# Experts' rows normalised after their gather, with the row statistics carried in slot order and the output copy issued later

## The diff under test

`row_d` holds `base` alone. The pass of ScalarE that made `h` for all nodes, and its stores, are gone. Reciprocal deviation and shift of each row go through the slot matmuls beside node and probability (128 columns instead of 64), half of that operand now being made by VectorE. ScalarE normalises the gathered rows of an expert, part by part, from one half of the buffer `hb` into the other. The output copy is one DMA, issued by SyncE once the rows of experts 0 and 1 have landed; the weights of expert 1 are issued at the start of `experts`. ScalarE clears `hb` in place of GpSimd, and its tables for the square root and the exponential are loaded ahead. In `experts` the transposes for the next expert stand in the middle of the second matmul group.

The diff, without the lists of semaphore names:

```diff
         var = sb("var2", [TT, NT])
-        nmr = sb("nmr", [TT, NT])
+        rs = sb("rstd_nmr", [TT, NT, 2])
...
         drop = sb("rt_drop", [TT, NT])
-        prb = sb("rt_prb", [TT, NT])
-        node1 = sb("rt_node1", [TT, NT])
+        nv = sb("node_prb", [TT, NT, 2])
         iota_s = sb("iota_s", [TT, 128])
         iota_t = sb("iota_t", [TT, EX * ST])
-        free = 4 * ST * D
-        in_place = m.words[0:TT, free:free + NT * 128].rearrange("p (t s) -> p t s", t=NT)
-        in_part = sb("in_part", [TT, NT, 2, EX * ST])
-        hit = m.words[0:TT, free + NT * 128:free + NT * (128 + EX * ST)].rearrange("p (t s) -> p t s", t=NT)
+        free = m.q3.rearrange("p t a d -> p (t a d)").bitcast(F32)
+        in_place = free[:, 0:NT * 128].rearrange("p (t s) -> p t s", t=NT)
+        in_part = free[:, NT * 128:NT * 256].rearrange("p (t v s) -> p t v s", t=NT, v=4)
+        hit = free[:, NT * 256:NT * (256 + EX * ST)].rearrange("p (t s) -> p t s", t=NT)
...
         rows_d = m.row_d.rearrange("(t p) d -> p t d", p=TT)
-        out_d = out.rearrange("(t p) d -> p t d", p=TT)
...
-
-        def h_stored(eng, g):
-            eng.wait_ge(S.h_made, LG * (g + 1))
-            eng.dma_start(rows_d[:, group(g), 0:D], m.h[:, group(g), :]).then_inc(S.row_stored, 16)
...
-                expert_weights(sp, m, io, 1, 1)
+                expert_weights(sp, m, io, 0, 0)
                 for g in range(NT // LG):
                     sp.wait_ge(S.x2_made, LG * (g + 1))
-                    sp.dma_start(rows_d[:, group(g), D:2 * D], m.base[:, group(g), :]).then_inc(S.row_stored, 16)
-                for g in (0, 2, 4):
-                    h_stored(sp, g)
+                    sp.dma_start(rows_d[:, group(g), :], m.base[:, group(g), :]).then_inc(S.row_stored, 16)
...
-                for hb in m.hb:
-                    pool.memset(hb[:, :, :], 0.0).then_inc(S.hb_made, 1)
...
                 pool.iota(iota_x[:, :], pattern=[[1, EX]], base=EX, channel_multiplier=0, allow_small_or_imprecise_dtypes=True).then_inc(S.rt_const, 1)
-                pool.iota(node1[:, :], pattern=[[TT, NT]], base=1, channel_multiplier=1, allow_small_or_imprecise_dtypes=True).then_inc(S.rt_const, 1)
+                pool.iota(nv[:, :, 0], pattern=[[TT, NT]], base=1, channel_multiplier=1, allow_small_or_imprecise_dtypes=True).then_inc(S.rt_const, 1)
...
-                pool.wait_ge(S.prb_made, 1)
+                pool.wait_ge(S.nmr_made, 1)
...
-                    pool.tensor_tensor(in_part[:, r, 0, :], hit[:, r, :], spread(node1[:, r], 2, EX * ST), ALU.mult)
-                    pool.tensor_tensor(in_part[:, r, 1, :], hit[:, r, :], spread(prb[:, r], 2, EX * ST), ALU.mult).then_inc(S.parts_known, 1)
-                pool.wait_ge(S.hb_made, 2)
+                    pool.tensor_tensor(in_part[:, r, 2:4, :], spread(hit[:, r, :], 2, 2), spread(rs[:, r, :], 3, EX * ST), ALU.mult).then_inc(S.parts_known, 1)
...
                 dve.wait_ge(S.std2_made, 1)
-                st.link(dve.reciprocal(var[:, :], var[:, :]))
-                dve.scalar_tensor_tensor(out=nmr[:, :], in0=mean[:, :], scalar=-1.0, in1=var[:, :], op0=ALU.mult, op1=ALU.mult).then_inc(S.nmr_made, 1)
+                st.link(dve.reciprocal(rs[:, :, 0], var[:, :]))
+                dve.scalar_tensor_tensor(out=rs[:, :, 1], in0=mean[:, :], scalar=-1.0, in1=rs[:, :, 0], op0=ALU.mult, op1=ALU.mult).then_inc(S.nmr_made, 1)
                 dve.wait_ge(S.gate_sum, NT)
-                st.link(dve.tensor_tensor(L[:, :, :], L[:, :, :], spread(var[:, :], 2, EX), ALU.mult))
+                st.link(dve.tensor_tensor(L[:, :, :], L[:, :, :], spread(rs[:, :, 0], 2, EX), ALU.mult))
...
                 st.link(dve.tensor_reduce(e1[:, :], pr[:, :, :], X, ALU.add))
-                dve.reciprocal(prb[:, :], e1[:, :]).then_inc(S.prb_made, 1)
+                st.link(dve.reciprocal(nv[:, :, 1], e1[:, :]))
...
+                    dve.wait_ge(S.hits_made, g + 1)
+                    dve.tensor_tensor(in_part[:, r, 0:2, :], spread(hit[:, r, :], 2, 2), spread(nv[:, r, :], 3, EX * ST), ALU.mult)
                     dve.tensor_tensor(in_place[:, r, :], spread(iota_s[:, :], 1, LG), spread(place[:, r], 2, 128), ALU.is_equal).then_inc(S.places_known, 1)
                 dve.wait_ge(S.slots_filled, 1)
-                st.then(dve.tensor_copy(m.prb_s[:, :], ps[:, EX * ST:2 * EX * ST]))
+                st.then(dve.tensor_copy(m.slot_v[:, :, :], ps[:, EX * ST:4 * EX * ST].rearrange("p (v s) -> p v s", v=3)))
...
-                def out_stored(g):
-                    act.wait_ge(S.x2_made, LG * (g + 1))
-                    act.dma_start(out_d[:, group(g), :], m.base[:, group(g), :]).then_inc(S.out_stored, 16)
-
-                expert_weights(act, m, io, 0, 0)
-                act.activation(warm[:, 0:1], m.one_col[0:1, :], ACT.Sqrt)
...
-                    if t % LG == 2 and t > LG:
-                        out_stored(t // LG - 1)
+                    if t == NT - 3:
+                        act.activation(warm[:, 0:1], m.one_col[0:1, :], ACT.Sqrt)
+                    if 4 <= t < 4 + 2 * ST:
+                        i = t - 4
+                        act.activation(m.hb[i // ST][:, i % ST, D:2 * D], m.one_col[:, :].to_broadcast([128, D]), ACT.Copy, scale=0.0).then_inc(S.hb_made, 1)
                 act.wait_ge(S.var2_made, 1)
                 act.activation(var[:, :], var[:, :], ACT.Sqrt).then_inc(S.std2_made, 1)
-                out_stored(NT // LG - 1)
-                act.wait_ge(S.nmr_made, 1)
-                for t in range(NT):
-                    act.activation(m.h[:, t, :], m.base[:, t, :], ACT.Identity, bias=nmr[:, t:t + 1], scale=var[:, t:t + 1]).then_inc(S.h_made, 1)
-                    if t % LG == 0 and t // LG in (2, 4):
-                        h_stored(act, t // LG - 1)
+                act.activation(warm[:, 1:2], m.one_col[0:1, :], ACT.Exp)
                 act.wait_ge(S.l_shifted, 1)
                 act.activation(pr[:, :, :], pr[:, :, :], ACT.Exp).then_inc(S.l_exp, 1)
+                act.wait_ge(S.hb_made, 2 * ST)
...
                         pe.wait_ge(S.parts_known, t // LG + 1)
-                    last = pe.matmul(ps[:, 0:2 * EX * ST], in_place[:, t, :], flat(in_part[:, t, :, :]), start=(t == 0), stop=(t == NT - 1))
+                    last = pe.matmul(ps[:, 0:4 * EX * ST], in_place[:, t, :], flat(in_part[:, t, :, :]), start=(t == 0), stop=(t == NT - 1))
...
             def _(sp):
+                expert_weights(sp, m, io, 1, 1)
+                for i in range(2 * MT):
+                    sp.wait_ge(S.ex_rows[i], 16)
+                sp.dma_start(out.rearrange("(t p) d -> p t d", p=TT), m.base[:, :, :]).then_inc(S.out_stored, 16)
...
+                def normal(e, par, k, i):
+
+                    act.wait_ge(S.ex_rows[par * MT + i], 16 * (k + 1))
+                    rows = slice(0, sizes[i])
+                    nmr, rstd = (at(m.slot_v[:, v, :].rearrange("p (e i) -> p e i", i=MT), e)[rows, i:i + 1] for v in (2, 1))
+                    act.activation(hb[par][rows, i, 0:D], hb[par][rows, i, D:2 * D], ACT.Identity, bias=nmr, scale=rstd).then_inc(S.hn_made, 1)
+
...
+                for i in range(MT):
+                    normal(0, 0, 0, i)
...
+                    ends = isinstance(e, int) and e == EX - 1
...
-                    if not (isinstance(e, int) and e == EX - 1):
+                    if not ends:
+                        for i in range(MT):
+                            normal(e + 1, 1 - par, k + par, i)
...
                     for i in range(MT):
-                        pool.indirect_dma_start(hb[par][0:sizes[i], i, :], None, m.row_d, node_of(e, i),
-                                                bounds_check=N - 1, oob_is_err=False).then_inc(S.ex_rows[par], 16)
+                        pool.indirect_dma_start(hb[par][0:sizes[i], i, D:2 * D], None, m.row_d, node_of(e, i),
+                                                bounds_check=N - 1, oob_is_err=False).then_inc(S.ex_rows[par * MT + i], 16)
...
                                                 bounds_check=N - 1, oob_is_err=False).then_inc(S.y_stored, 16)
-                pool.wait_ge(S.row_stored, 32 * (NT // LG))
+                pool.wait_ge(S.row_stored, 16 * (NT // LG))
                 rows_of(0, 0)
                 rows_of(1, 1)
-                pool.wait_ge(S.out_stored, 16 * (NT // LG))
+                pool.wait_ge(S.out_stored, 16)
...
                         dve.sem_inc(S.down_read, 1)
-                        st.link(dve.tensor_scalar(v, v, m.prb_s[rows, MT * e + i:MT * e + i + 1], None, ALU.mult))
+                        st.link(dve.tensor_scalar(v, v, m.slot_v[rows, 0, MT * e + i:MT * e + i + 1], None, ALU.mult))
...
                         st.link(dve.copy_predicated(l, f, v))
-                        if i == 0:
-                            dve.wait_ge(S.ex_rows[par], 16 * MT * (e // 2 + 1))
+                        dve.wait_ge(S.ex_rows[par * MT + i], 16 * (e // 2 + 1))
...
```

(25 more changed lines are left out.)

## The program it belongs to

```python
h = layernorm(x)                                   # per row: (x - mean) / sqrt(var + eps)
probs = softmax(h @ gate_w + gate_b)               # 8 experts, top 1
idx = argmax(probs); prb = probs[idx]
pos = (cumsum(one_hot, axis=0) * one_hot).sum(-1) - 1
kept = pos < 489                                   # capacity of an expert
buf[idx, pos] = h                                  # (8, 489, 256)
hmid = relu(buf @ w1 + b1)                         # (8, 489, 1024)
ybuf = hmid @ w2 + b2                              # (8, 489, 256)
y = nan_to_num(ybuf[idx, pos] * (prb * kept))
return x + y
```

## The kernel as it stood

| what | value |
|---|---|
| median of 3 runs | 1354.12 us (1352.72 to 1365.86) |
| the profiled execution: its time, its span | 1353.75 us, 1351.9 us |
| busy PE / DVE / ACT / POOL | 968.1 / 873.1 / 472.5 / 687.9 us |
| mean granted TensorE clock | 0.824 |
| 1054 to 1083 us: granted clock, DMA rate | 0.50, 120 GB/s |
| 1083 to 1111 us: granted clock, DMA rate | 0.50, 97 GB/s |
| 1111 to 1126 us: granted clock, DMA rate | 0.80, 34 GB/s |
| 1144 to 1175 us (31.00 us, one expert): PE busy, granted clock | 30.93 us, 1.00 |

### One profiled run, no edit

The page is one execution under the profiler, slowest core; times in us unless marked ns, Lnnn a source line. Parts: engine busy times, 40 slices in busy tenths (PEclk is TensorE's granted clock), DMA queues, the critical chain, the costliest instruction groups (busy, mean ns, idle before and its releaser), DMA issues. The chain is left out here.

```text
span 1351.9 us, 18430 instructions
## 1 busy us (share of the span) xinstructions
PE 968.1 (72%) x4059; PEld 661.7 (49%) x4060; DVE 873.1 (65%) x1756; ACT 472.5 (35%) x1296; POOL 687.9 (51%) x1050
## 2 busy tenths in 40 slices
PE   5889656666577766766757666676767149999996
PEld 3455533444455544544535444454545136667664
DVE  4878638777687776777867777767867223334443
ACT  3555334433333433333433334333432312221120
POOL 2434454567766767666777776667310041322231
PEclk9989767777887777877787877777779559999998
DMA  4343550465666555555565555555224331433320
GB/s 142 103 99 89 148 150 29 118 168 147 172 162 163 156 144 154 163 137 141 142 159 152 153 135 133 144 135 154 78 86 147 120 101 45 149 111 104 107 97 7
DMA packets 83484, 170.46 MB, mean 126 GB/s; under 512 B 15830, under 2 KB 50444, under 8 KB 83445
## 3 DMA queue, kind: packets, MB, share of 16 engines
q0 software_dynamic: 39488, 113.13, 31.6%
q1 hardware_dynamic: 36187, 48.72, 11.3%
q10 hardware_dynamic: 7770, 8.16, 1.9%
HBM read 166.03 MB, written 20.85 MB: 138 GB/s over the span
## 5 line engine op out<-in xcount | busy, mean ns | idle before, releaser
L965 POOL DMA_INDIRECT slot<-kv_d,idx x408 | 423.6, 1038 | 224.9 <-DVE at_pv L1074 157.7
L1207 PE MATMUL at_pa<-at_pv,at_hot 128*125 128x264 f32 x880 | 300.4, 487 | 164.2 <-issue 104.6
L1207 PEld LDWEIGHTS at_pa<-at_pv,at_hot 128*125 128x125 f32 x880 | 192.4, 236 | 245.8 <-issue 157.1
L1197 PE MATMUL at_pq<-q,at_hotT 125*128 x1320 | 197.9, 315 | 10.9 <-POOL at_sign L951 7.2
L1058 DVE TENSOR_TENSOR at_prod<-at_pq,slot 128x1024 f32<-128x1024 f32 x110 | 133.9, 1218 | 55.4 <-DMA slot<-kv_d,idx 21.5
L1197 PEld LDWEIGHTS at_pq<-q,at_hotT 125*128 125x128 bf16 x1320 | 143.4, 112 | 51.5 <-issue 16.7
L996 ACT ACTIVATE at_hot<-at_habs,one_col 128x500 f32<-128x500 f32 x110 | 78.3, 712 | 196.2 <-PE at_pa L1207 90.4
L1074 DVE TENSOR_TENSOR at_pv<-slot,at_pp 128x1056 f32<-128x1056 f32 x110 | 136.8, 1244 | 10.9 <-issue 5.4
L1088 DVE TENSOR_TENSOR agg<-agg,at_pa 125x264 f32 x220 | 92.7, 421 | 74.1 <-remote 55.4
L992 ACT ACTIVATE at_habs<-iota_w,nloc_e 128x125 f32<-128x125 f32 x440 | 138.0, 384 | 3.4
L1065 DVE TENSOR_REDUCE at_sc<-at_prod 128x32 f32<-128x1024 f32 x110 | 133.4, 1213 | 2.0
(11 more groups left out here) (315 smaller groups left out, 1276.4 us busy)
## 6 DMA issues: line engine op xcount, KB each, us to landing
slot<-in_w SPq DMA_DIRECT2D x14, 1024.0 KB
locrow<-loc_d SPq DMA_DIRECT2D x28, 500.0 KB
slot<-kv_d,idx POOLq DMA_INDIRECT x408
kv_d<-vst SPq DMA_DIRECT2D x25, 128.9 KB
base<-in_x SPq DMA_DIRECT2D x5, 625.0 KB
kv_d<-kst SPq DMA_DIRECT2D x25, 125.0 KB
row_d<-base SPq DMA_DIRECT2D x5, 625.0 KB
out<-base ACTq DMA_DIRECT2D x5, 625.0 KB
```

The lines of the kernel that those rows point to most:

```text
L965: pool.indirect_dma_start(slot[par][:, u, :], None, m.kv_d, bass.IndirectOffsetOnAxis(ap=m.idx[:, par, u:u + 1].bitcast(U32), axis=0), bou ...
L1197: mm = pe.matmul(pq[q % 2][:, u * D:(u + 1) * D], hotT[:, 4 * q + u, :], at(m.q3, wins[u // 2])[:, part, :], start=(part == 0), stop=(part ...
L1207: mm = pe.matmul(pa[p % 2][:, 0:H * VW], hot[:, u % 8, :], pv[:, u % 8, :, :].rearrange("p h c -> p (h c)"), start=(u % 2 == 0), stop=(u % ...
```

## Expected

The prediction took ScalarE's sequencer, then the stores into the scratch rows, as the bounds where the change acts; 12 + 19 - 6 + 4 - 3 = 26 us gained gave 1327 us, range 1318 to 1335.

## Measured

Run time went down by 2.6%.

The kernel after takes 1317.01 us (median of 10 runs, 1307.13 to 1328.47) against 1350.80 of the kernel before (10 runs, 1345.29 to 1365.86): a ratio of 0.9736, 95% interval 0.9699 to 0.9774. The ratio is of fast runs alone, which leaves out the run at 1328.47 us, in a slower state. The forecast was 1327 us, 1318 to 1335.

A forecast was written before the change was run, and what follows sets the result against it.

The forecast's parts named there:

- the tile loop: Eight later tiles should take about 11 us, not 20.4, without ScalarE's output-copy issues: 9 us gained, less 1 for a table load.
- The wait for the exponential: After the routing, VectorE's 19.34 us idle behind the pass making normalised rows goes with that pass: 19 us gained.
- The first divisor operation: It took 4.06 us instead of 0.10 while GpSimd cleared buffers; moving the clearing to ScalarE gives 4 us.
- The end of the stores: Before the first gather: stores end earlier, leaving about 1.3 us of barrier and issue after the slots are known; 4 gained.
- the price of the doubled columns: Slot matmuls: 50 go from 10.90 us to 16 at half clock, 5 given back, plus 1 for VectorE's part of the operand.
- up to 5 regained if the clock rose: Slot matmuls: up to 5 us more gain, outside the sum of 26, if the clock rises during them.
- the forecast gain of 26: Whole kernel: 12 + 19 - 6 + 4 - 3 = 26 us gained.
- The rows normalised at the last moment and the weights beside the gathers: Before expert 0: normalising the last part costs 0.6 us, expert 1's weights beside the gathers about 2; 3 lost in the sum.
- For the experts nothing was forecast: Expert stage: each expert keeps TensorE full for 31 us, so no gain was expected there.
- The way to slower: Late output copy holds first scatters and expert 2's gather; TensorE idles over 30 us, ending near 1362 us; slower: chance 0.02.

## Afterwards

### Why the prediction had the waits right and mis-priced the slot matmuls

Main cause of the outcome: ahead of the expert stage the kernel before made normalised rows for all 3,125 nodes, stored them, and copied the output, and this was in the way twice. On ScalarE, the pass over the rows and the issuing of stores held up the exponential, for which VectorE waited 19.34 us, and the issuing of the output copy held up the tile loop for 9.65. Behind that stood the stores themselves, 9.6 MB at about 120 GB/s, which kept the first gather waiting. The change takes both away at once, and from the start of `finish` to the end the traces show 348.85 us before and 311.36 after, 37.5 less. The wait for the exponential (19.3), the tile loop (9.65) and the wait for the stores (4.2) are 33.2 of it.

That both had to go was shown by undoing either. With the same stores moved from ScalarE's queue to SyncE's in the kernel before, the loop fell by 9.7 us and the wait for the exponential by 14.2, and the whole by only 4.1 of 348.85: the first gather then came 25.66 us after the copy of the slots, as it waited for the stores. With ScalarE kept busy for 27 us ahead of the exponential in the kernel after, with no store added, VectorE waited 19.21 us again and the kernel gave back 19.7.

Point by point:

- The tile loop, forecast at 9 us less 1 for a table load, gained 9.65. Five tiles take 6.92 us undisturbed, and the rest was ScalarE's sequencer held at a DMA issue. With the output copy given back to ScalarE the loop took 46.20 us, and with the same copy issued by SyncE 37.14. The table load cost nearly nothing: the loop took 37.32 us with it, and 37.25 in the kernel before with its stores moved to SyncE, which has no load there.
- The first divisor operation, forecast at 4, gave 3.5: it took 4.05 us beside GpSimd's clearing of buffers and 0.56 without it. The 0.10 us that the prediction set against it is a piece of the chain of waits; the same operation later in that kernel takes 0.18. The Trainium skill, "SBUF — State Buffer", section "Who interferes with whom", says that VectorE in a two-port mode, which a `tensor_scalar` like this one can enter, shares a port pair with GpSimd, and that the first to issue holds the pair for its whole instruction. The trace is in line with that: the clears began at 1003.02 us, the operation at 1003.05, and it ended at 1007.10, after the clears at 1006.58. Which mode it ran in, no row shows.
- The wait for the exponential, forecast at 19, gave 19.3.
- The end of the stores, forecast at 4, gave 4.2. The Trainium skill, "DMA: Bandwidth & Descriptors", section "Why a DMA increments its semaphore by 16 and not by 1", says that a DMA is split over the largest number of engines up to 16 that divides its outer dimension on both sides. For 125 rows an estimate by that rule is 5 engines, and the trace agrees: the stores kept the DMA share at 0.34, near 5 of 16, at about 120 GB/s.
- The step that failed is the price of the doubled columns. The prediction scaled the 50 slot matmuls of 64 columns, 10.90 us at a granted clock of 0.50, to 16 us for 128 columns and added 1 for VectorE's part of the operand: 6 us given back, with up to 5 regained if the clock rose. Their stage gained 1.1 instead. The width cost nothing: at 0.50 the kernel after has 14 matmuls of 128 columns in 3.00 us, and with 64 columns put back there are 24 in 5.00 us, 0.21 us each. In both stretches the weight loads, one of the same size for each matmul, were busy as long as the matmuls (3.00 and 5.00 us); that they set this pace fits, but was not isolated.
- The clock was the smaller part of that miss. With 64 columns put back it stayed at 0.50 and the stage took 13.88 us, 0.4 more than the 13.50 before. With 128 columns it went from 0.50 to 1.00 within the stage, which took 12.43; after the rise VectorE, with 2.02 us for a group of five tiles, set the pace. By an estimate from these two stages the rise is worth about 1.5 us. The time without work before the stage was not the reason for the low clock of the kernel before: after 26.22 us of idle the stage took 12.43 as after 7.04.
- The slot stage is 7 of the 11 us between the forecast gain of 26 and the 37.5 of the traces; the experts (2.4) and the tile loop (1.65) are most of the rest. Against the medians, 3.3 of the 10 us by which the kernel after came in under 1327 are the kernel before itself: 1350.80 us in 10 runs, and 1354.12 in the three known at the forecast. That part is not the change's doing.
- The rows normalised at the last moment and the weights beside the gathers, forecast at 3 lost, lost 2.65: the chain after the second gather shows 6.60 us until it lands, then ScalarE's normalising. How the loss splits between the two was not isolated.
- For the experts nothing was forecast, and they gained 2.4 us. The prediction took an expert for 31 us, which was the length of a stretch of the view and not an expert's; the chain of waits has 28.1 before and 27.8 after. After, the second matmul group takes 13.84 us in two halves, with the next transposes between them; before, it took up to 14.10 and began up to 0.09 late. How this gain splits was not isolated. What was shown is that the place of the transposes is what makes normalising on ScalarE free: with them ahead of the second matmul group the experts took 21.3 us more.
- The way to slower, a late output copy that holds the scatters, did not come about, but not by much: the copy's traffic ended between 1095.0 and 1095.5 us, and the first scatter, which waited for the rows of expert 0, went out at 1098.97. The move is also no gain: with the copy in the tile loop, issued by SyncE, it took 310.62 us from `finish` to the end against 311.36.

What stays open: why the clock rises in the stage with 128 columns and not with 64, and what holds a matmul at 0.21 us at the low clock whatever its width, is told here by the rows alone.

### To carry to other kernels

Where two waits end near each other, here the exponential behind ScalarE and the gathers behind the stores, price both before counting a gain on one: moving the issues alone was worth 4.1 us, the whole change, which also drops most stores ahead of the gathers, 37.5. Don't issue large stores from an engine that computes in the same stage: waits of 2.20 to 7.36 us for ScalarE's issues stand in the chain of the kernel before, and with the same stores issued by SyncE the tile loop fell from 46.97 us to 37.25. When an operation grows in one dimension, look for a row that says whether its time follows that dimension at all, and ask who else sets the pace of its stage, before scaling the old time.

### What the hardware showed beyond expectation

Twice the columns took less time in the slot stage: 128 columns in 12.43 us, 64 columns in 13.88. At a granted clock of 0.50 a matmul of either width came every 0.21 us, and the clock rose to 1.00 in the stage with 128 columns and stayed at 0.50 in the one with 64. And an issue of the same 625 KB store held ScalarE's sequencer for 0.55 and 0.29 us the first two times in the tile loop, and for 4.11 and 6.04 us the next two. Between the first two issues the core's DMA already moved 104 GB/s on average, and 115 between the next two, so other stores under way are not enough for the long hold; what more it takes was not isolated.
